# Four rotary head steps in another order, and their length products in two sets

**Profiler page.** The page is one execution under the profiler, slowest core; times in us unless marked ns, Lnnn a source line. Parts: engine busy times, 40 slices in busy tenths (PEclk is TensorE's granted clock), DMA queues, the critical chain, the costliest instruction groups (busy, mean ns, idle before and its releaser), DMA issues.

```text
span 660.3 us, 21240 instructions
## 1 busy us (share of the span) xinstructions
PE 590.6 (89%) x9214; PEld 424.9 (64%) x9214; DVE 333.3 (50%) x726; ACT 396.0 (60%) x900; POOL 184.9 (28%) x244
## 2 busy tenths in 40 slices
PE   6999979969978988987799999996999999998996
PEld 5666547737746755763587687654787767775553
DVE  4677444345426515533567625568656368565200
ACT  2889566586576667659747657534344333464764
POOL 9002232121203212215612100146644237330000
PEclk9999999899989989999889899789888779799999
DMA  8999250000000000000000000000000000000000
GB/s 349 426 424 417 93 229 32 2 0 33 2 0 30 0 0 2 2 2 0 1 3 4 2 2 35 2 1 3 4 3 3 2 2 4 2 3 2 1 18 18
DMA packets 7191, 35.67 MB, mean 54 GB/s; under 512 B 3138, under 2 KB 3522, under 8 KB 4802
## 3 DMA queue, kind: packets, MB, share of 16 engines
q1 hardware_dynamic: 7106, 34.42, 13.0%
HBM read 33.86 MB, written 0.56 MB: 52 GB/s over the span
## 4 chain that ended last, share of the span: by engine, by line
PE 66%; ACT 15%; DVE 10%; issue 4%; POOL 2%; DMA 1%; DVEq 1%; ACTq 0%; SPq 0%; POOLq 0%
PE banks L468 8%; PE banks L797 6%; PE banks L548 5%; PE banks L590 4%; PE banks L454 4%; PE banks L347 3%; PE banks L380 3%; PE banks L310 3%; PE banks L1004 3%; PE banks L1086 3%; PE banks L564 3%; PE banks L555 2%; PE banks L1073 2%; PE banks L434 2%; PE banks L600 2%
## 5 line engine op out<-in xcount | busy, mean ns | idle before, releaser
L428 POOL TENSOR_TENSOR ES<-ES,stats 98x272 f32<-98x272 f32 x48 | 33.0, 688 | 127.8 <-DVE stats L424 127.8
L462 ACT COPY arena<-banks 128x272 f32<-128x272 f32 x96 | 32.7, 388 | 38.3 <-PE banks L454 38.2
L548 PE MATMUL banks<-Z,arena 64*128 64x272 f32 x256 | 51.0, 504 | 4.9 <-DVE NR L1448 4.3
L1173 ACT ACTIVATE arena<-arena 128x3072 f32<-128x3072 f32 x16 | 44.2, 2764 | 18.2 <-DMA arena<-in_img 18.1
L1669 POOL TENSOR_TENSOR arena<-arena,NR 128x544 f32<-128x544 f32 x32 | 40.1, 1258 | 50.8 <-DVE NR L1448 50.6
L454 PEld LDWEIGHTS banks<-PH,VT 32*64 32x64 f32 x1536 | 41.0, 132 | 13.0 <-issue 10.7
L454 PE MATMUL banks<-PH,VT 32*64 32x68 f32 x1536 | 47.8, 225 | 0.9 <-ACT arena L462 0.9
L341 POOL TENSOR_SCALAR Z<-NR,lvec 128x272 f32<-128x272 f32 x32 | 21.2, 666 | 93.0 <-DVE NR L335 73.1
L797 PE MATMUL banks<-arena,VT 128*64 128x256 f32 x384 | 46.6, 394 | 0.6 <-DMA arena<-in_img 0.6
L310 PE MATMUL banks<-SQ,consts 128*128 128x272 f32 (+1 forms) x112 | 37.7, 443 | 10.5 <-ACT SQ L319 8.5
L347 PE MATMUL banks<-Z,AB 128*128 128x272 f32 x128 | 37.0, 410 | 5.6 <-POOL Z L341 4.5
(11 more groups left out here) (208 smaller groups left out, 1283.4 us busy)
## 6 DMA issues: line engine op xcount, KB each, us to landing
arena<-in_img SPq DMA_DIRECT2D x16, 1536.0 KB, 15.2
arena<-in_ff_r SPq DMA_DIRECT2D x1, 2064.0 KB, 11.2
LW<-in_layers SPq DMA_DIRECT2D x4, 483.5 KB, 3.4
arena<-in_rot_w SPq DMA_DIRECT2D x1, 1216.0 KB, 6.5
PH<-in_w_patch SPq DMA_DIRECT2D x1, 768.0 KB, 3.7
arena<-in_win_w SPq DMA_DIRECT2D x1, 704.0 KB, 3.7
out<-arena SPq DMA_DIRECT2D x8, 68.0 KB
arena<-in_top_w SPq DMA_DIRECT2D x1, 512.0 KB, 3.1
```

Of the source, the lines that this page charges most:

```text
L428: nc.gpsimd.tensor_tensor(probs(p, half), probs(p, half), per_row(rc, p, half), ALU.mult).then_inc(probs_ready[p], 1)
L462: nc.scalar.copy(QO[:, p, j:IMG:4, :, :].rearrange("p s h t -> p s (h t)"), bank(p, j % 2)[:, 0:N].rearrange("p (s c) -> p s c", s=SETS)). ...
L548: last = nc.tensor.matmul(bank(p, half)[:, 0:N], w[rows(half), :], zv(p)[rows(half)], start=True, stop=True)
L1173: nc.scalar.activation(sqi[tick % SQ_RING], img[tick % RING], ACT.Square).then_inc(img_sq, 1)
```

**Timings so far.**

- median of 3 runs: 666.57 us (664.4 to 680.86)
- the profiled execution: 662.35 us
- its span: 660.3 us
- mean granted TensorE clock: 0.936
- busy: TensorE / ScalarE / VectorE / GpSimd: 590.6 / 396.0 / 333.3 / 184.9 us
- chain that ended last: TensorE / ScalarE / VectorE / GpSimd: 66% / 15% / 10% / 2%

**Task.**

```python
def _L1_attn_ref(x, wq, wkv, wo, q_norm_w, k_norm_w):
    q = x @ wq.T                      # 16 heads of 64
    ...
    q = _rmsnorm(_rope(q), q_norm_w)  # rope: x1*cos - x2*sin, x1*sin + x2*cos
    k = _rmsnorm(_rope(k), k_norm_w)  # rmsnorm: x * rsqrt(mean(x*x) + eps) * w
    ...
    scores = jnp.einsum('bqgtd,bqgsd->bqgts', q, k) * scale
    scores = jnp.where(mask[None, None, None], scores, NEG)
    attn = jax.nn.softmax(scores, axis=-1)
    out = jnp.einsum('bqgts,bqgsd->bqgtd', attn, v)
    ...
    return out @ wo.T
```

**Patch.** The head steps of two pairs of heads run as plain, plain, swapped, swapped instead of plain, swapped, plain, swapped. The 32 length products of two pairs, which were issued in one go ahead of the second swapped query, are issued as 16 ahead of each of the two swapped queries. The list of steps, their due times and the lags of the pieces stay.

```diff
+        def heads_turn(g, n):
+
+            two, m = divmod(n, 4)
+            return QUADS * g + 2 * two + m % 2, m >= 2
+
-        def pe_rot_lengths(pe, p, two):
-            for i in range(IMG):
+        def pe_rot_lengths(pe, p, two, part):
+            for i in range(IMG // 2 * part, IMG // 2 * part + IMG // 2):
                 for half in range(HALVES):
...
-            last.then_inc(var_psum[p], 4)
+            last.then_inc(var_psum[p], 2)
...
-        def act_rot_squares(act, p, k):
-            act.wait_ge(centered[p], C_TILE + 2 * k + 2)
+        def act_rot_squares(act, p, g, n):
+            k, _ = heads_turn(g, n)
+            act.wait_ge(centered[p], C_TILE + 2 * QUADS * g + n + 2)
...
                 elif kind.startswith("heads"):
-                    k = QUADS * g + n // 2
-                    if n % 2 == 0:
-                        if n:
-                            pe.wait_ge(r_turned[p], 2 * k + 2)
-                        elif g:
-                            pe.wait_ge(x_ready[p], X_ROT + g)
-                        else:
-                            pe.wait_ge(v_ready[p], LAYERS + 2)
-                        pe_rot_query(pe, p, rotw[:, k, :])
+                    k, swapped = heads_turn(g, n)
+                    if n:
+                        pe.wait_ge(r_turned[p], 2 + 2 * QUADS * g + n)
+                    elif g:
+                        pe.wait_ge(x_ready[p], X_ROT + g)
                     else:
-                        pe.wait_ge(squared[p], K_TILE + 2 * k + 3)
-                        pe.wait_ge(r_turned[p], 2 * k + 3)
-                        if n % 4 == 3:
-                            pe_rot_lengths(pe, p, n // 4)
-                        pe_rot_query(pe, p, rotw[:, ROT_PAIRS + k, :])
+                        pe.wait_ge(v_ready[p], LAYERS + 2)
+                    if swapped:
+                        pe.wait_ge(squared[p], K_TILE + 1 + 2 * (QUADS * g + 2 * (n // 4) + 2))
+                        pe_rot_lengths(pe, p, n // 4, n % 2)
+                    pe_rot_query(pe, p, rotw[:, ROT_PAIRS * swapped + k, :])
...
-                    if n % 2 == 0:
-                        act_rot_squares(act, p, QUADS * g + n // 2)
+                    if n % 4 < 2:
+                        act_rot_squares(act, p, g, n)
...
-            def query_turn(p, k, swapped):
-                dve.wait_ge(centered[p], C_TILE + 2 * k + 2 + swapped)
+            def query_turn(p, g, n):
+                k, swapped = heads_turn(g, n)
+                dve.wait_ge(centered[p], C_TILE + 2 * QUADS * g + n + 2)
...
-            def query_finish(p, k):
-                pool.wait_ge(r_turned[p], 2 * k + 4)
+            def query_finish(p, g, n):
+                k, _ = heads_turn(g, n)
+                pool.wait_ge(r_turned[p], 2 + 2 * QUADS * g + n + 1)
...
-                elif kind.startswith("heads") and n % 2:
-                    query_finish(p, QUADS * g + n // 2)
+                elif kind.startswith("heads") and n % 4 >= 2:
+                    query_finish(p, g, n)
```

More of the change, by code:

```diff
@@ L1538, in _ @@
                 elif kind.startswith("heads"):
-                    query_turn(p, QUADS * g + n // 2, n % 2)
+                    query_turn(p, g, n)
                 elif kind == "top":
```

**After the run.** The edit saved 1.3% of the run time.

The kernel after takes 656.56 us (median of four executions, 652.75 to 657.25). The kernel before takes 665.49 us (four executions). The ratio is 0.9866, with a 95% interval of 0.9818 to 0.9914, so the change made the kernel 1.3% faster. Two later comparisons gave 0.9864 (0.9751 to 0.9978) and 0.9855 (0.9756 to 0.9953).

A forecast was written before the change was run, and what follows sets the result against it. The prediction took TensorE to bound the kernel where the change acts. From 666.6 us it took off 2 us, about a quarter of 8.8 us of waits, for 664.6 us, with a range of 659 to 671 us.

The forecast's parts named there:

- TensorE bounds the kernel there: Rotary part: TensorE has the most work, busy 14.65 of 20 us even in its emptiest stretch, 440 to 460 us.
- The waits for turns shrink by about 2 us: Head steps: a quarter of TensorE's 8.8 us of waits for VectorE turns before length products and queries goes, about 2 us.
- Nothing else on the path changes: Whole path: besides about 2 us of TensorE waits nothing moves, so 666.6 us becomes 664.6 us.
- GpSimd's adds come in twos and hold up VectorE: Second swapped turns: VectorE waits about 0.4 us for GpSimd in each of 16 steps, giving about 671 us; no separate chance.

**Why the prediction was wrong.**

**The main cause of the gain is TensorE's clock.** In the rotary part of the two profiles the granted clock was 0.85 before and 0.91 after, about 58 and 34 us at 1.2 GHz (41 us in two further profiles of the kernel after). TensorE ran the same products in 171.89 instead of 182.39 us, and idled 13.4 instead of 12.7 us. Span times mean granted clock measures what the kernel would take if the clock never fell. Over 39 executions of the kernel before it was 616.8 to 623.0 us, although the time went from 652.31 to 676.52 us. Over nine executions of the kernel after it was 618.7 to 623.1 us, at a median clock of 0.950 in place of 0.929. In medians: 0.071 of a 665.6 us span was lost to the clock before, 47 us, and 0.050 of 653.4 us after, 33 us. So about 14 us came back, and span times clock rose by about 3 us (619.2 to 622.0). Of these 3 us the traces show about 1 us as more idle time of TensorE in the rotary part (12.7 us before; 13.4, 13.7 and 13.7 us in three profiles after); where the rest lies is open.

**"TensorE bounds the kernel there": right.** It was busy for about 93% of the rotary part in both kernels.

**"The waits for turns shrink by about 2 us": right, and of no worth.** The prediction took a quarter off TensorE's waits for VectorE's turns of a piece, by estimate. Those waits fell from 9.4 to 6.6 us. But 2.2 us of new waits for ScalarE's copies of probabilities and 1.2 us for GpSimd's adds came in their place, so TensorE's idle time did not fall.

**"Nothing else on the path changes": this is the step that failed.** The sum was 666.6 - 2 = 664.6 us. It had one term, idle time, and took each product at a fixed duration. The trace of the kernel before already showed otherwise: the granted clock was 0.93 from 440 to 460 us and 0.76 from 495 to 545 us, and a record of a query product lasted from 388 to 819 ns. The missing term is the time at the lower clock in the rotary part, 24 us fewer there in the profiles, each of them half lost, so 12 us against a forecast of 2. The time, 656.56 us, fell below the range of 659 to 671 us.

**"GpSimd's adds come in twos and hold up VectorE", the way to a slower kernel: did not happen.** VectorE's sine turns waited 0.4 us in all for those adds.

**What of the change does it.** With the order alone, and all 32 length products of a call in one go ahead of the second swapped query, the kernel took 660.8 and 661.5 us, against medians of 669.5 and 666.65 us before on the same chip, with span times clock unchanged; so the order works through the clock. With the split alone in the old order (half of the calls) it took 672.3 us against 669.5, no gain. With the length products left out the old order took 650.5 and the new 648.5 us, so without them the order is worth about 2 us. Length products stretched from 1.23 to 2.8 us per call, in the old order, took the clock down to 0.899 and the time to 710.8 us. Together this shows that most of the gain of the order needs the length products, and that it comes through the clock. That the old order loses the clock in the stretches around these narrow products is the likely reading. They are not the only such places: with the products left out the clock was still 0.942 and 0.946. How the order does it is open. In one place of the old order a block of 64 two-column records stands behind a wait for a turn of 0.55 us, and 13.7 us at half clock follow; after, the block is halved and that wait is gone. But another fall of the kernel before, and the longest one after (17.1 us), came behind 7 us in which TensorE was busy without a gap. How much of the gain belongs to the split on top of the order is open too: nine of thirteen executions of the kernel after lie below all fourteen of the order alone, but the kernel with the new order and whole length products ahead of the first swapped query took 659.06 us, at a clock of 0.945.

The Trainium skill, "TensorE: Matmul & The Clock Gate", Part 1, says that the throttled clock is the default and that activity of the array releases it, with two levels, 1.2 and 2.4 GHz. The traces agree on the levels (the granted clock was 0.50 or 1.00 at any time). They add that TensorE, busy for all of 13.7 us by its records, stayed at the lower one.

The same part also says that the number of slow products at the start of one and the same kernel varies from run to run. Here it is the mean clock of the whole span that varies, 0.916 to 0.956 for the kernel before; no run here shows the number at the start.

**What to carry to other kernels.**

Where TensorE is busy over nine tenths and its granted clock is below 1, split its time into idle time, work at the full clock and time lost to the clock before pricing a change of order; span times granted clock separates the last from the others in one line. A change of order that removes neither work nor waits can still pay: the same work in another order was worth 1.3% here with TensorE's idle time unchanged. One fall of the clock that goes away in a trace is not yet the cause; look at every fall of both kernels, since two executions of the kernel after kept the clock up at that place and still took 669.38 and 671.28 us. A kernel whose clock varies between executions needs several of them, with the clock beside each time, before 1% is believed.

**What the runs showed of the hardware.**

The time of one kernel moved by 24 us (652.31 to 676.52) between executions with nothing changed, and it followed the granted clock: span times clock stayed within about 1% (616.8 to 623.0 us). Part of such a movement lies in stretches that the change does not touch: in three profiles of the kernel after the opening part took 414.7, 420.8 and 422.6 us.

The clock fell, and stayed at half, also while TensorE was busy without a gap by its records: for 7.00 of 7.00 us before a fall at 476.4 us, and for 6.80 of 6.80 us behind it, in the kernel before.

Three products of 170 columns, each put between runs of two-column products, took about 0.5 us each at the full clock, and a call went from 1.23 to 2.8 us; 272-column products one behind the other took 0.73 us for a pair. So the added products cost more than their columns. No run separates what the rest is: the change of shape, the weights loaded anew each time, or something else.
